# Expert outputs added to x by accumulating DMAs, and B broadcast from three bf16 parts on 96 partitions

### What does this kernel compute?

```python
def block(x):                                   # Mamba, then an FFN
    n = layernorm(x) ; x = x + mamba(n) ...
def mamba(x):
    xc = silu(conv8(in_proj(x)))                # z is the gate
    dt, B, C = split(x_proj(xc), [8, 16, 16])
    delta = softplus(dt @ dt_proj + b)
    h[t] = h[t-1] * exp(delta*A) + delta * B[t] * xc   # 16 states a channel
    y = (h * C).sum(states) + xc * D
    return (y * silu(z)) @ out_proj
x = x + block(layernorm(x))
n = layernorm(x)
p = softmax(n @ router); cw = top-2 of 8 experts, renormalised, else 0
x = x + sum_e cw[:, e] * (silu(n @ w1[e]) @ w2[e])  # all 8 experts, dense
```

### What was edited?

The additions of expert outputs to x (`add_expert`) become accumulating DMAs on GpSimd's queue for the first seven units; the last two units, the halves of the last sequence, keep the addition by instruction. All that waited for an addition now waits through `wait_added`, which looks at the landing count or at the old semaphore. B and C are split in three bf16 parts on 96 partitions in place of two fp32r parts on 64: ScalarE copies the first as bf16, VectorE takes the rest as fp32 (`resid`), ScalarE rounds the rest for the second part and for the subtraction, and VectorE subtracts for the third. The broadcast matmul is then in bf16 from 96 partitions. `selr` and its making go.

```diff
+BY_DMA = (NU - 2) * NE
-        bc = sb("bc", [BCR, 2 * T], FP32R)
+        bc = sb("bc", [BCP, 2 * T], BF16)
-        crow = sb("crow", [2 * NS, T])
+        resid = sb("resid", [BCP, T])
+        mid32 = sb("mid32", [BCP, T])
+        crow = mid32[0:2 * NS, :]
+        midp = mid32[:, :].bitcast(BF16)[:, 0:T]
...
+        def wait_added(engine, k):
+            if k <= BY_DMA:
+                engine.wait_ge(acc_landed, 16 * k)
+            else:
+                engine.wait_ge(acc_done, k - BY_DMA)
...
-                     ("bc", (7,), FRONT, 0, bc_done, 1, 1), ...
+                     ("bc", (7,), FRONT, 0, resid_done, 1, 1), ...
...
-                    nc.tensor.matmul(pg[0:BCR, 0:length(b)], xbcw[:, 0:BCR], of(xc, b), ...
+                    nc.tensor.matmul(pg[0:BCP, 0:length(b)], xbcw[:, :], of(xc, b), ...
...
-                nc.tensor.matmul(wide(bank, b), selr[:, row:row + 1].broadcast_to([BCR, P]), of(bc, b), ...
+                nc.tensor.matmul(wide(bank, b), sel[:, row:row + 1].broadcast_to([BCP, P]), of(bc, b), ...
             def broadcast_B(b, n):
                 if n == 0:
-                    pe.wait_ge(bc_done, b + 1)
-                    if b == 0:
-                        pe.wait_ge(selr_done, 1)
+                    pe.wait_ge(bc_done, 2 * b + 2)
...
ScalarE and VectorE, weigh(b, e):
                 if b * NE + e >= 2:
-                    act.wait_ge(acc_done, b * NE + e - 1)
+                    wait_added(act, b * NE + e - 1)
...
ScalarE, slot 7:
-                        if front >= 2:
-                            act.wait_ge(B_mm, (front - 1) * NS)
-                        nc.scalar.activation(of(bc, front), pG[BANK["bc"]][0:BCR, ...
+                        nc.scalar.activation(of(bc, front), pG[BANK["bc"]][0:BCP, ...
ScalarE, slot 10:
+                    if front is not None and n == 10:
+                        act.wait_ge(resid_done, front + 1)
+                        nc.scalar.activation(wide(midp, front)[64:96, :], wide(resid, front)[64:96, :], ACT.Copy).then_inc(midp_done, 1)
+                        nc.scalar.activation(of(bc, front)[32:64, :], wide(resid, front)[32:64, :], ACT.Copy).then_inc(bc_done, 1)
VectorE, slot 8:
-                        low = of(bc, front)[2 * NS:BCR, :]
-                        nc.vector.tensor_tensor(low, pG[BANK["bc"]][2 * NS:BCR, 0:length(front)], low.bitcast(FP32),
-                                                ALU.subtract).then_inc(bc_done, 1)
+                        nc.vector.tensor_tensor(wide(resid, front), pG[BANK["bc"]][0:BCP, 0:length(front)], of(bc, front),
+                                                ALU.subtract).then_inc(resid_done, 1)
VectorE, slot 11:
+                    if n == 11 and front is not None:
+                        dve.wait_ge(midp_done, front + 1)
+                        nc.vector.tensor_tensor(of(bc, front)[64:96, :], wide(resid, front)[64:96, :], wide(midp, front)[64:96, :],
+                                                ALU.subtract).then_inc(bc_done, 1)
GpSimd:
             def add_expert(b, e):
                 pool.wait_ge(ym_done, b * NE + e + 1)
                 if b * NE + e >= 1:
-                    pool.wait_ge(acc_done, b * NE + e)
-                nc.gpsimd.tensor_tensor(xu(b), xu(b), ym[:, e % 2, 0:length(b)], ALU.add).then_inc(acc_done, 1)
+                    wait_added(pool, b * NE + e)
+                if b * NE + e < BY_DMA:
+                    nc.gpsimd.dma_start(xu(b), ym[:, e % 2, 0:length(b)], accum_op=ALU.add).then_inc(acc_landed, 16)
+                else:
+                    nc.gpsimd.tensor_tensor(xu(b), xu(b), ym[:, e % 2, 0:length(b)], ALU.add).then_inc(acc_done, 1)
```

More of the change, by code:

```diff
@@ L22 @@
 BCP = 96
-BCR = 64
 V_CONVB, V_DTB, V_D, V_G1, V_B1, V_G2, V_B2, V_FB, V_ALOG = 0, 1, 2, 3, 4, 5, 6, 7, 11
@@ L94, in mamba_moe @@
         sel = sb("sel", [BCP, 2 * NS], BF16)
-        selr = sb("selr", [BCR, NS], FP32R)
         tie = sb("tie", [P, NE * NE])
@@ L174, in mamba_moe @@
         z_mm, zs_done, bc_mm, bchi_done = sem("z_mm"), sem("zs_done"), sem("bc_mm"), sem("bchi_done")
-        selr_done, bc_done = sem("selr_done"), sem("bc_done")
+        resid_done, midp_done, bc_done = sem("resid_done"), sem("midp_done"), sem("bc_done")
         delta_mm, delta_read, expd_done, lnd_done = sem("delta_mm"), sem("delta_read"), sem("expd_done"), sem("lnd_done")
@@ L192, in mamba_moe @@
         stored = sem("stored")
+        acc_landed = sem("acc_landed")
         crow_done, crow_stored = sem("crow_done"), sem("crow_stored")
@@ L276, in _ @@
                 if 0 <= b < NU:
-                    sp.wait_ge(acc_done, b * NE + NE)
+                    wait_added(sp, b * NE + NE)
                     batch, j = UNITS[b][0], UNITS[b][1] // P
@@ L313, in _ @@
                      ("z", (5,), FRONT, 0, zs_done, 1, 1), ("t2", (6,), MIDDLE, 1, x2T_done, 1, 1),
-                     ("bc", (7,), FRONT, 0, bc_done, 1, 1), ("h0", (7,), MIDDLE, 1, hid_done, HF, 1),
+                     ("bc", (7,), FRONT, 0, resid_done, 1, 1), ("h0", (7,), MIDDLE, 1, hid_done, HF, 1),
                      ("h1", (8,), MIDDLE, 1, hid_done, HF, 2), ("h2", (9,), MIDDLE, 1, hid_done, HF, 3),
@@ L389, in product @@
                 elif name == "bc":
-                    nc.tensor.matmul(pg[0:BCR, 0:length(b)], xbcw[:, 0:BCR], of(xc, b), start=True, stop=True).then_inc(bc_mm, 1)
+                    nc.tensor.matmul(pg[0:BCP, 0:length(b)], xbcw[:, :], of(xc, b), start=True, stop=True).then_inc(bc_mm, 1)
                 elif name == "delta":
@@ L410, in broadcast @@
             def broadcast(row, bank, b, done):
-                nc.tensor.matmul(wide(bank, b), selr[:, row:row + 1].broadcast_to([BCR, P]), of(bc, b), start=True, stop=True).then_inc(done, 1)
+                nc.tensor.matmul(wide(bank, b), sel[:, row:row + 1].broadcast_to([BCP, P]), of(bc, b), start=True, stop=True).then_inc(done, 1)
             def broadcast_B(b, n):
                 if n == 0:
-                    pe.wait_ge(bc_done, b + 1)
-                    if b == 0:
-                        pe.wait_ge(selr_done, 1)
+                    pe.wait_ge(bc_done, 2 * b + 2)
                 if b * NS + n >= R_B:
@@ L477, in _ @@
             nc.scalar.activation(expA[:, :], vec[:, V_ALOG:V_ALOG + NS], ACT.Exp).then_inc(expA_done, 1)
-            nc.scalar.activation(selr[:, :], sel[0:BCR, 0:NS], ACT.Copy).then_inc(selr_done, 1)
             act.wait_ge(deltaw_mm, 1)
@@ L578, in body @@
                         nc.scalar.activation(wide(crow, front), pG[BANK["bc"]][0:2 * NS, 0:length(front)], ACT.Copy).then_inc(crow_done, 1)
-                        if front >= 2:
-                            act.wait_ge(B_mm, (front - 1) * NS)
-                        nc.scalar.activation(of(bc, front), pG[BANK["bc"]][0:BCR, 0:length(front)], ACT.Copy).then_inc(bchi_done, 1)
+                        nc.scalar.activation(of(bc, front), pG[BANK["bc"]][0:BCP, 0:length(front)], ACT.Copy).then_inc(bchi_done, 1)
                     if front is not None and n == 3:
@@ L749, in weigh @@
                 if b * NE + e >= 2:
-                    dve.wait_ge(acc_done, b * NE + e - 1)
+                    wait_added(dve, b * NE + e - 1)
                 nt = blocks(b)
```

### What does the profiler show before the change?

One profiled execution on the slowest core, in us unless ns is written; L12 is line 12 of the kernel. 1 busy time (PEld: TensorE's weight loads), 2 busy tenths in 40 slices (PEclk: granted clock), 3 DMA queues, 4 the chain that ended last, 5 costly groups with the idle time before them and its releaser, 6 DMA issues.

```text
span 563.8 us, 7889 instructions
## 1 busy us (share of the span) xinstructions
PE 480.2 (85%) x2465; PEld 347.0 (62%) x2465; DVE 415.4 (74%) x736; ACT 401.0 (71%) x771; POOL 405.4 (72%) x445
## 2 busy tenths in 40 slices
PE   1737465798689999999999999979999998998986
PEld 0423133235446876587667776867687777787876
DVE  2068968886976789878988898889979668845330
ACT  4397671857299678977797879676966957865663
POOL 3264893777476869796889788978788786675433
PEclk9958557568678999999999999998999999999999
DMA  7460275055305450355134623561344045232000
GB/s 221 183 267 34 49 178 223 0 149 153 149 1 139 96 216 3 77 141 202 51 73 136 194 69 68 141 203 60 76 113 131 3 85 119 60 45 32 20 10 10
DMA packets 20410, 58.89 MB, mean 104 GB/s; under 512 B 2032, under 2 KB 13344, under 8 KB 14736
## 3 DMA queue, kind: packets, MB, share of 16 engines
q1 hardware_dynamic: 16240, 41.60, 21.1%
q0 software_dynamic: 4128, 16.78, 15.4%
HBM read 39.24 MB, written 2.36 MB: 74 GB/s over the span
## 4 chain that ended last, share of the span: by engine, by line
POOL 48%; issue 18%; PE 17%; ACT 7%; DVE 5%; DMA 3%; SPq 1%; POOLq 0%; ACTq 0%; DVEq 0%
POOL hC L891 22%; POOL xs L879 9%; PE pO L441 5%; POOL rstd L869 4%; PE pH L431 4%; DMA hC<-hC 3%; PE pG L379 3%; POOL hC L899 2%; POOL delta L932 2%; DVE hs L778 1%; PE pG L408 1%; ACT xn L508 1%; PE pBC L411 1%; POOL reld L928 1%; POOL xs L914 1%
## 5 line engine op out<-in xcount | busy, mean ns | idle before, releaser
L891 POOL TENSOR_TENSOR hC<-hs,hC 128x512 f32<-128x512 f32 (+1 forms) x144 | 176.3, 1244 | 56.7 <-DVE hs L778 56.6
L778 DVE TENSOR_TENSOR_SCAN hs<-dA,pBC 128x512 f32<-128x512 f32 (+1 forms) x128 | 145.9, 1140 | 0.1
L441 PEld LDWEIGHTS pO<-m2w,hm 128*128 128x128 f32 x1024 | 123.1, 193 | 13.8 <-issue 12.0
L441 PE MATMUL pO<-m2w,hm 128*128 128x128 f32 x1024 | 128.8, 278 | 1.4 <-ACT ym L521 1.2
L431 PE MATMUL pH<-x3T,m1wp 128*128 128x512 f32 (+1 forms) x432 | 115.0, 403 | 8.8 <-ACT hm L619 8.7
L879 POOL TENSOR_TENSOR xs<-xs,ym 128x512 f32<-128x512 f32 (+1 forms) x72 | 87.2, 1211 | 42.8 <-ACT ym L521 34.1
L673 DVE TENSOR_TENSOR pBC<-u,pBC 128x512 f32<-128x512 f32 (+1 forms) x144 | 90.0, 625 | 34.4 <-PE pBC L411 34.3
L411 PE MATMUL pBC<-bc,selr 64*128 64x512 f32 (+1 forms) x144 | 74.6, 521 | 32.4 <-DVE hs L778 32.4
L431 PEld LDWEIGHTS pH<-x3T,m1wp 128*128 128x128 f32 x432 | 75.4, 194 | 28.6 <-ACT hm L619 10.8
L501 ACT ACTIVATE dA<-delta,negA 128x512 f32<-128x512 f32 (+1 forms) x144 | 84.8, 663 | 0.1
L619 ACT ACTIVATE hm<-pH 128x512 f32<-128x512 f32 (+1 forms) x144 | 72.5, 550 | 15.1 <-PE pH L431 14.0
(11 more groups left out here) (99 smaller groups left out, 645.2 us busy)
## 6 DMA issues: line engine op xcount, KB each, us to landing
hC<-crows SPq DMA_DIRECT2D x28, 1024.0 KB, 4.6
hC<-hC POOLq DMA_DIRECT2D x14, 1024.0 KB, 6.9
hC<-crows SPq DMA_DIRECT2D x8, 512.0 KB, 3.8
hC<-hC POOLq DMA_DIRECT2D x4, 512.0 KB, 5.5
out<-xs SPq DMA_DIRECT2D x7, 256.0 KB, 5.6
hid<-in_moe_w SPq DMA_DIRECT2D x1, 1024.0 KB, 6.1
m2w<-in_moe_w SPq DMA_DIRECT2D x1, 1024.0 KB, 8.1
ym<-in_conv_rows SPq DMA_DIRECT2D x1, 512.0 KB
```

The lines of the kernel that those rows point to most:

```text
L441: last = nc.tensor.matmul(tok(pO, j), hm[:, (e % 2) * FE + f, j * P:(j + 1) * P], m2w[:, e, f, :], start=(f == 0), stop=(f == FE - 1))
L778: nc.vector.tensor_tensor_scan(hs[:, n % R_H, 0:length(scan)], dA[:, n, 0:length(scan)], wide(B_bank(scan, n), scan), carry[:, n:n + 1] if ...
L891: nc.gpsimd.tensor_tensor(hC[:, n, 0:length(scan)], hs[:, n % R_H, 0:length(scan)], hC[:, n, 0:length(scan)], ALU.mult).then_inc(hC_done, 1)
```

### How long did it take before?

| | |
|---|---|
| Time, median of 3 | 564.18 us (561.46 to 566.77) |
| Time of the profiled execution | 565.61 us |
| Its span | 563.8 us |
| PE busy | 480.2 us (85%) |
| DVE busy | 415.4 us (74%) |
| POOL busy | 405.4 us (72%) |
| ACT busy | 401.0 us (71%) |
| DMA of GpSimd's queue | 4128 packets, 16.78 MB |

### What happened to the run time?

New time over old: 1.013, so slower.

The changed kernel took 572.08 us (median of 4 runs, 569.25 to 575.8), the kernel before 565.47 us beside it (median of 4): a ratio over all executions of 1.013, 95% interval 1.0087 to 1.0174 (the two medians alone give 1.012). It is slower by a little over 1%. The profiled execution has a span of 567.3 us.

What follows compares the result with a forecast made beforehand. Nearly all engines were taken as full at once, with the chain of waits through GpSimd. Additions and cheaper broadcasts were to give some 1.5 us per round over about seven rounds, 10 us: 554 us, 8 in 10 between 538 and 572.

Steps and rivals of the forecast that it cites:

- The split into three bf16 parts: TensorE: sixteen broadcasts per round go to bf16, gaining 0 to 7.9 us; 4 us taken, VectorE letting only part through.
- three extra instructions: Two more ScalarE copies and one more VectorE subtraction, at most 0.7 us each, with slots to spare before the first broadcast.
- half of the broadcast's price: TensorE: with no bf16 matmul row, half of the 7.9 us upper limit per round was assumed saved, 4 us.
- The forecast's sum: Both parts together: some 1.5 us less per round over about seven rounds, 10 us.
- The additions: the step that failed: GpSimd: eight additions per round become DMA issues; saving less a partly hidden stall, net about 1 to 2 us per round.
- The saving: GpSimd: eight 1332 ns additions per round become issues of 858 ns, 3.8 us less per round.
- The stall: GpSimd: an issue waits for the previous addition, queued behind a 1 MB hC addition; about 3 us lost per round.
- the four hs buffers: Buffers expected to hide part of GpSimd's stall of about 3 us per round; no size given for that part.
- The forecast's own counter-case: Every addition's landing stalls GpSimd, 2 us per round beyond its own adds; bf16 frees nothing binding: 14 us more, 578 us.

### Why was the prediction wrong?

The forecast was 554 us, faster; the kernel is slower, at 572.08 us.

**The main cause.** GpSimd's instructions start in the order of its program, and the program lets it issue an adding DMA only when the one before has landed, since both add to the same place; while it waits, all behind it waits too. With all 56 DMAs and all their bytes kept, but every second one sent to another place in the units 2 to 6, so that none there waits for its immediate predecessor (those experts' parts then do not reach the output), the kernel took 555.68 us: 16.4 us less. In the changed kernel GpSimd stood 33.6 us in 14 such waits, in that run 7.9 us in four.

**The split into three bf16 parts: right in kind, too large in size.** It was forecast that the broadcasts get cheaper on TensorE, by 4 us a round of which a part comes through, and that three extra instructions of at most 0.7 us each fit in. With the split alone the kernel took 555.96 us against 564.66, 8.7 us less, and VectorE's wait for the broadcasts fell from 34.3 to 15.7 us. A broadcast's matmul fell from a mean of 521 to 401 ns in the changed kernel and its weight load from 201 to 102 ns over the whole span; in the middle rounds, 495 to 386 ns, that is 1.7 us for a round's sixteen. The forecast had taken half of the broadcast's price where about a quarter of the matmul's went. Of the extra instructions, ScalarE's two copies took 626 and 629 ns at the median as forecast, VectorE's subtraction 1133 ns, above its bound, but no chain of waits that ended last holds it. The forecast's sum, 1.5 us a round, is no more than what it had netted for the additions alone (1 to 2 us), so the split's gain stood in it at next to nothing.

**The additions: the step that failed.** The forecast set 3.8 us saved by eight cheaper GpSimd entries per round against one stall of about 3 us, partly hidden, and netted a gain of 1 to 2 us a round. That net is the step that failed: with the DMAs alone, B split as before, the kernel took 584.69 us, 20.0 us more than before. Three terms were off:

- The saving: an issue took 999 ns over the whole span where 858 ns, the row of the larger hC DMA, had been put in, and GpSimd's other records grew beside the issues (hC from 1244 to 1386 ns). Its busy time, issues included, fell by 13.4 us (405.4 to 392.0), 1.9 us for each of the seven rounds with such additions, where 3.8 had been forecast.
- The stall: some 3 us a round is what the middle rounds show (the wait was 3.16 us near 308 us, behind the 1 MB DMA, as forecast; the landing came 7.67 us after its issue, forecast 8 to 9). But over the whole run there were 14 waits of 33.6 us in all, 4.8 us for each of the seven rounds. The forecast gave every round about 50 us. In the kernel before, the middle rounds take 57 (GpSimd's hC DMA of slot 8 starts at 232.96, 290.10 and 347.01 us); towards the end the half-length units come in and rounds get shorter, 42.0 us between the last two of these marks in the changed kernel, while the experts' units, which run two rounds behind the scan, are still whole and a landing still takes 3.8 us at the median. So 13.0 of the 33.6 us came in five waits between 466 and 535 us. Against the split alone, the changed kernel was 2.8 us ahead at 342 us and lost 15.7 us after it; against the run with two places it was 0.5 us behind at 342 us and 12.6 us behind at the end.
- What stands behind the stall: the forecast let the four hs buffers (what VectorE's scan may run ahead of GpSimd) hide part of it, and did not look at what follows in GpSimd's order. Behind the addition of slot 14 comes the shift of the next layer norm, in slot 15, and with it the transposes and the experts of the next round. ScalarE's wait for the shift rose from 11.6 to 33.5 us, TensorE's for the normalised tile from 16.5 to 42.2. With only that one addition moved behind the shift, the wait fell to 8.2 us and the kernel took 565.73 us, 6.4 us less than the changed one at the median (four of its ten executions were no faster than the changed kernel's fastest), though the stalls stayed at 31.9 us.

The two parts do not add up: 20.0 less 8.7 would be 11.3 us slower, and together they measured 6.6 (572.08 less 565.47). Why the split softens the additions by 4.7 us was not tried, and each of the three times is uncertain by 2 us or more; with the DMAs alone GpSimd stood 40.8 us for landings, with the split beside them 33.6.

The forecast's own counter-case, that every landing stalls GpSimd, the bf16 matmuls free nothing, and the time ends at 578 us, named the right mechanism for the loss, and it was given too little weight. It was not right throughout: 14 of the 56 issues stood waiting for a landing, and the split did free time.

One reading was wrong without bearing on the sum: the forecast put GpSimd's DMA issues on top of its 44.54 us in the 50 us from 265, but the 42 instructions counted there hold two issues already.

Neither the traffic nor the issue nor TensorE's clock carries the loss: the run with two places had the same 56 DMAs, a share of the DMA engines no lower (30.5% for GpSimd's queue against 29.8%), hC instructions as long in the records (1391 ns against 1386), and a granted clock of 0.898 against 0.896 of full speed, and it took 16.4 us less. What the saved GpSimd time is worth without any stall stays open: that run is level with the split alone (555.68 and 555.96 us), but still had 7.9 us of waits in units 0 and 1.

The wait itself could not just be dropped. The Trainium skill, "DMA: Bandwidth & Descriptors", section "Rules for kernel authors", says that an accumulating DMA reads its target and writes it later with nothing holding the bytes in between, and that one has to wait for the earlier DMA's semaphore; no run here lets two additions to one place overlap, so none shows what that would do.

### What carries over to other kernels?

Moving an accumulation from an engine that works in program order to DMAs trades its busy time for a chain of landings: price the landing, behind whatever shares its queue, against the shortest gap between two links, the ends of the pipeline with smaller tiles included. Then look at what stands behind the waiting issue in that engine's program, for it pays the stall; issuing the link after the urgent instruction, or giving neighbouring links different targets, takes it off. A change of two parts is worth splitting: here one part gained 8.7 us and the other, alone, lost 20.0.

### What did the runs show of the hardware?

- The landing of an adding DMA of 256 KB took 3.3 us at least, 3.8 at the median and 9.4 at most, of one of 1 MB 7.2 at the median: a quarter of the bytes is half of the time. The Trainium skill, "DMA: Bandwidth & Descriptors", section "Anatomy of one DMA", gives a fit of 2.0 us plus the bytes at 436 GB/s for a DMA that GpSimd issues; as an estimate that is 2.6 and 4.4 us. The trace's adding DMAs within SBUF took longer, and the measurement decides.
- GpSimd's records overlap around an issue: in the changed kernel the hC instruction behind the issue of 307.98 us begins at 308.59, before the issue's 0.87 us are over. So its longer mean (1386 ns against 1244) is not all lost time: the run with two places had 1391 ns and took 555.68 us, the run with the split alone 1239 ns and 555.96 us.
- The matmul with a bf16 one-hot column on 96 partitions took 383 ns at the median, in fp32r on 64 partitions 494 (256 and 512 columns together), and its weight load 100 ns against 183. The VectorE subtraction on 32 partitions into bf16, with both operands in SBUF, took 1133 ns at the median, not the 683 of its fp32r predecessor, which read one operand from PSUM; which of the differences makes it longer was not tried.
